# First cross attention in halves of TensorE's array, the last key behind all groups' values, probabilities normalised ahead of their transposes

## The chip, the cores and the metric

The kernel runs on one core of a Trainium2 chip. A core has TensorE (PE, with its weight loads shown apart as PEld), VectorE (DVE), ScalarE (ACT), GpSimd (POOL) and SyncE (SP), which issues DMAs; each engine has its own program in the same kernel, and they wait for each other by semaphores. The metric is the device time of one execution in microseconds.

## The reference

The program is a two-layer network on 64 batches of 32 tokens of 256 features, with a context of 257 rows of 256 features for each batch. Each layer has a cross attention to the context, a second sequence layer and a mixture of experts; the whole reference has six such sublayers. The change touches the first one alone:

```python
x = x + _L0_xattn_ref(_layernorm(x), ctx_1024, ctx_1024, Wq, b_q, Wk, b_k, Wv, b_v, Wo, b_o)

D, H, DH = 256, 16, 16
Q = (q @ Wq + b_q).reshape(B, Tq, H, DH)          # Tq = 32
K = (k @ Wk + b_k).reshape(B, Tk, H, DH)          # Tk = 257
V = (v @ Wv + b_v).reshape(B, Tk, H, DH)
scores = jnp.einsum('bthd,bshd->bhts', Q, K) / jnp.sqrt(jnp.float32(DH))
P = jax.nn.softmax(scores, axis=-1)
out = jnp.einsum('bhts,bshd->bthd', P, V).reshape(B, Tq, D)
return out @ Wo + b_o
```

## The kernel before

The sublayers run one after the other. The first is `cross_attention_0`, in three stages, each its own block with a barrier behind it: `project_queries`, the loop over the batches (its tiles begin with cross_in in the profile), and `project_rows` (cross_out).

The 16 heads of 16 features lie in four groups of four heads, so a group has 64 features; two groups share one of the two chunks of 128 features (KT = 2). For one batch the four heads of a group and their 32 queries make 128 rows of scores.

In the loop the order of the work is written out by hand on each engine, two batches in a turn (`turn`), with the next batch's first part (`nxt`) between the parts of this one (`t`). TensorE's order for a turn is: `front(nxt)`, the keys and values of the next context, 12 matmuls each, as three fp32r products of high and low parts (L1346, L1354); `transposes(t)`, the probabilities of the first 256 keys in eight transposes (L1378); the scores of groups 0 and 1 of the next batch (L1368); `end_transpose(t)`, the 257th key's (L1385); `values(t)`, eight fp32 products of two instructions each, into a bank of 128 rows by 256 features (L1393), with the 257th key added by one product of four rows (L1397); then the scores of groups 2 and 3.

A score is a product over all 128 features of a chunk. To keep the heads apart, GpSimd makes a copy of the queries for every head of the chunk with the other heads' features set to zero (`q_own`, L1317). It is 128x512 for a batch, and ScalarE and VectorE split it into a high and a low part (L1444, L1512). In the values the turned probabilities are the stationary operand (128 columns) and the group's 64 features of `v` stream past it.

VectorE takes each score's maximum (L1523), ScalarE the exponential with its row sum (L1456). The probabilities are not normalised: after the values, VectorE takes the reciprocal of the sums (L1529) and multiplies it in while it writes `attended_rows`, in four operations (L1536). There are two banks for scores, so groups 2 and 3 wait for the exponentials of groups 0 and 1. Between these ScalarE casts the context after next (L1439) and VectorE takes its low part (L1502), in that order on each engine's queue.

The 257th key's values of all batches are computed at the start (L1331). GpSimd clears `v_end` (L1307), four DMAs from SyncE place each group's part into it (L1298), and TensorE waits for these (`end_placed`) ahead of its first projection.

`project_rows` loads its weights, transposes the attended rows on TensorE (L1202), adds the value bias on ScalarE (L1227), multiplies by the output weights (L1215) and adds to X on VectorE (L1235), while GpSimd adds the output's bias to X (L1193).

Of the kernel before, what the change touches and what calls it, by code (L numbers as in the profile page):

```python
# [15 lines left out]
F32R = mybir.dt.float32r  # L16
ALU = mybir.AluOpType
# [4 lines left out]
CTX = 257  # L22
# [1109 lines left out]
def project_queries(nc, A, XT, Q, stage, weights, bias):  # L1132

    NB = 512
    with Space(nc, stage) as sp:
# [3 lines left out]
        loaded, made, copied = (sp.sem(n) for n in ("loaded", "made", "copied"))  # L1139
# [29 lines left out]
def project_rows(nc, stage, X, rows, ident, weights, bias_in, bias_out):  # L1169

    AHEAD, NB = 2, 4
    with Space(nc, stage) as sp:
        w = sp.sb("w", [P, KT, D])
        b_in = sp.sb("b_in", [P, KT])
        b_out = sp.sb("b_out", [P, D])
        rows_t = [sp.sb(f"rows_t{s}", [P, KT, P]) for s in range(NB)]
        ps_t = [sp.ps(f"ps_t{s}", [P, BANK]) for s in range(NB)]
        ps_y = [sp.ps(f"ps_y{s}", [P, BANK]) for s in range(NB)]
        loaded, bias_loaded, biased, turned, copied, made, added = (
            sp.sem(n) for n in ("loaded", "bias_loaded", "biased", "turned", "copied", "made", "added"))  # L1180
        with sp.block() as block:

            @block.sync
            def _(sync):
                sync.dma_start(w[:, :, :], weights).then_inc(loaded, 16)
                sync.dma_start(b_in[:, :], bias_in).then_inc(loaded, 16)
                sync.dma_start(b_out[:, :], bias_out.to_broadcast([P, D])).then_inc(bias_loaded, 16)

            @block.gpsimd
            def _(pool):  # L1190
                pool.wait_ge(bias_loaded, 16)
                for t in range(TILES):
                    nc.gpsimd.tensor_tensor(X[:, t, :], X[:, t, :], b_out[:, :], ALU.add).then_inc(biased, 1)  # L1193

            @block.tensor
            def _(pe):

                def turn(t):
                    if t >= NB:
                        pe.wait_ge(copied, KT * (t - NB + 1))  # L1200
                    for c in range(KT):
                        last = nc.tensor.transpose(ps_t[t % NB][:, c * P:(c + 1) * P], rows[:, t, c * P:(c + 1) * P], ident[:, :])  # L1202
                    last.then_inc(turned, 1)

                for t in range(AHEAD):
                    turn(t)
                pe.wait_ge(loaded, 32)
                for t in range(TILES):
                    if t + AHEAD < TILES:
                        turn(t + AHEAD)  # L1210
# [1674 lines left out]
```

## Time and profile before

| | |
|---|---|
| time, median of 3 runs (lowest, highest) | 3416.25 us (3412.93, 3418.78) |
| the profiled execution's time; its span | 3415.43 us; 3413.7 us |
| PE busy over the span; PEld; DVE; ACT; POOL | 85%; 69%; 59%; 49%; 33% |
| values L1393, x1024: PE busy; mean of a load | 129.5 us; 194 ns |
| scores L1368, x768: PE busy; mean of a load | 126.0 us; 189 ns |
| query copies L1317, x64, on POOL: busy | 67.1 us |
| output of the values L1536, x256, on DVE: busy | 56.5 us |

Matmuls are pipelined, so their own lengths overlap; the distance between the starts of two groups tells how long one takes on the engine. In the timeline a row is a run of like instructions: its start, the time from the first's start to the last's end, the engine, the line, the operation, the output and inputs, the number of instructions, and in brackets how long the engine was idle before and what ended that. "issue" is idle time in which the engine waited for nothing that the profile shows.

### The profile page before, as it was taken

The numbers are of one execution on the slowest core, as the hardware profiler recorded it, in microseconds if no ns is written. First come the engines' busy times: TensorE is split into PE (matmuls) and PEld (weight loads), VectorE is DVE, ScalarE is ACT, GpSimd is POOL, SyncE is SP. The second block draws the span as 40 slices with busy tenths as digits, with TensorE's granted clock in tenths as the row PEclk, the third lists the DMA queues.
The fourth block names the chain that finished last, engine by engine and source line by source line (L and its number), as shares of the span: only waits on it lengthen the run. The fifth ranks groups of instructions, "written<-read, shape, count | busy, mean of one in ns | idle before, by whom it ended". The sixth has DMA issues, their size and how long they took to land. (4 is left out here: it accounts for less than half of the span.)

```text
span 3413.7 us, 62807 instructions
## 1 busy us (share of the span) xinstructions
PE 2894.4 (85%) x20071; PEld 2352.8 (69%) x20071; DVE 2002.1 (59%) x4263; ACT 1689.1 (49%) x3898; POOL 1123.7 (33%) x1053
## 2 busy tenths in 40 slices
PE   5999999663299999489999999997768968887998
PEld 3999998552166666377878787886357726766887
DVE  2565564565633333367676676765288648855776
ACT  3666665431022222166666666675467546743332
POOL 2111111102133333245454544431077517730110
PEclk8999999885599999799999999999889989997999
DMA  1111110001266666321111111110000000000001
GB/s 51 31 34 34 31 34 23 14 2 40 73 199 200 198 200 197 139 65 53 58 56 56 57 54 57 54 50 15 19 1 1 1 0 1 1 1 24 23 23 34
DMA packets 114918, 187.88 MB, mean 55 GB/s; under 512 B 21282, under 2 KB 75876, under 8 KB 114164
## 3 DMA queue, kind: packets, MB, share of 16 engines
q1 hardware_dynamic: 95458, 129.27, 12.0%
q0 software_dynamic: 15360, 48.25, 5.1%
q10 hardware_dynamic: 3986, 8.83, 0.7%
q8 instruction: 72, 1.18, 0.1%
q14 instruction: 42, 0.34, 0.0%
HBM read 147.53 MB, written 38.70 MB: 55 GB/s over the span
## 5 line engine op out<-in xcount | busy, mean ns | idle before, releaser
L2605 POOL TENSOR_TENSOR mamba_scan_inp<-mamba_dtu,mamba_scan_b_all 128x512 f32<-128x512 f32 x256 | 319.8, 1273 | 104.2 <-ACT mamba_scan_b_all L2622 50.9
L2730 DVE TENSOR_TENSOR_SCAN mamba_scan_h<-mamba_scan_dec,mamba_scan_inp 128x512 f32<-128x512 f32 x256 | 298.2, 1207 | 29.0 <-ACT mamba_scan_dec L2629 26.1
L711 POOL DMA_INDIRECT chosen_rows<-table,top_slots x192 | 181.7, 946 | 284.2 <-DVE chosen_y L821 243.0
L1838 PE MATMUL cross_ps_s<-cross_kv_t,cross_q_keys 128*128 128x290 f32 x1536 | 254.3, 307 | 21.1 <-ACT cross_kv_t L2020 15.5
L1838 PEld LDWEIGHTS cross_ps_s<-cross_kv_t,cross_q_keys 128*128 128x128 f32 x1536 | 222.6, 191 | 53.0 <-issue 22.1
L2044 ACT ACTIVATE cross_probs<-cross_ps_s,cross_row 128x289 f32<-128x289 f32 x256 | 128.4, 502 | 189.8 <-DVE cross_row L2239 189.6
L1872 PE MATMUL cross_ps_z<-cross_probs_t,cross_kv 128*128 128x512 f32 x768 | 220.9, 410 | 1.1
L2629 ACT ACTIVATE mamba_scan_dec<-mamba_dt,mamba_decay 128x496 f32<-128x496 f32 x256 | 173.3, 679 | 82.0 <-DVE mamba_scan_h L2730 81.9
L361 PE MATMUL moe_experts_pair<-moe_experts_x,moe_experts_wgu 128*128 128x512 f32 x816 | 199.5, 394 | 15.5 <-POOL moe_experts_wd L337 15.5
L1317 POOL TENSOR_TENSOR cross_in_q_own<-cross_Q,cross_in_own 128x512 f32<-128x512 f32 x64 | 67.1, 1049 | 433.1 <-DVE cross_in_q L1512 433.1
L821 DVE TENSOR_SCALAR chosen_y<-chosen_ps_y,chosen_rows 128x256 f32<-128x256 f32 x192 | 81.1, 477 | 208.8 <-PE chosen_ps_y L751 208.8
L2675 PE MATMUL mamba_scan_ps_y<-ident,mamba_scan_weighed 128*128 128x128 f32 x1536 | 195.8, 278 | 0.0
L2670 PE MATMUL mamba_scan_ps_t<-ident,mamba_scan_h 128*128 128x128 f32 x1024 | 154.7, 285 | 42.9 <-ACT mamba_scan_weighed L2637 32.5
L751 PE MATMUL chosen_ps_y<-chosen_wd,chosen_hidden 128*128 128x256 f32 x768 | 181.3, 386 | 5.7 <-DVE chosen_hidden L831 1.4
L2675 PEld LDWEIGHTS mamba_scan_ps_y<-ident,mamba_scan_weighed 128*128 128x128 f32 x1536 | 185.2, 195 | 0.0
L751 PEld LDWEIGHTS chosen_ps_y<-chosen_wd,chosen_hidden 128*128 128x128 f32 x768 | 140.6, 190 | 60.0 <-issue 43.5
L361 PEld LDWEIGHTS moe_experts_pair<-moe_experts_x,moe_experts_wgu 128*128 128x128 f32 x816 | 150.2, 190 | 44.3 <-POOL moe_experts_wd L337 15.7
L1456 ACT ACTIVATE cross_in_probs<-cross_in_ps_s,cross_in_row 128x257 f32<-128x257 f32 x256 | 118.0, 464 | 116.1 <-DVE cross_in_row L1523 116.0
L785 ACT COPY chosen_x_t<-chosen_ps_x 128x384 f32<-128x384 f32 x128 | 55.1, 482 | 241.4 <-PE chosen_ps_x L735 241.4
L2670 PEld LDWEIGHTS mamba_scan_ps_t<-ident,mamba_scan_h 128*128 128x128 f32 x1024 | 115.5, 144 | 80.5 <-ACT mamba_scan_weighed L2637 47.8
L1523 DVE TENSOR_REDUCE cross_in_row<-cross_in_ps_s 128x1 f32<-128x257 f32 x256 | 100.3, 425 | 102.7 <-PE cross_in_ps_s L1368 102.7
L1872 PEld LDWEIGHTS cross_ps_z<-cross_probs_t,cross_kv 128*128 128x128 f32 x768 | 137.9, 191 | 28.7 <-DVE cross_probs_t L2230 7.7
(331 smaller groups left out, 7035.6 us busy)
## 6 DMA issues: line engine op xcount, KB each, us to landing
chosen_wgu<-in_L_ffn_up SPq DMA_DIRECT2D x64, 384.0 KB, 3.7
y_rows<-chosen_y SPq DMA_DIRECT2D x64, 384.0 KB, 2.4
cross_in_ctx_t<-in_ctx_t SPq DMA_DIRECT2D x64, 257.0 KB, 2.7
cross_raw<-in_ctx SPq DMA_DIRECT2D x64, 256.0 KB, 2.8
cross_kv_tail<-tail_parts SPq DMA_DIRECT2D x64, 99.0 KB
chosen_wd<-in_L_ffn_down SPq DMA_DIRECT2D x64, 96.0 KB
tail_parts<-cross_latent_parts SPq DMA_DIRECT2D x48, 128.0 KB
moe_experts_wgu<-in_L_ffn_up SPq DMA_DIRECT2D x17, 256.0 KB, 2.6
```

The lines of the kernel that those rows point to most:

```text
L361: last = nc.tensor.matmul(pair[n % 2][:, half, :], wgu_parts[s][a][:, k, col:col + FP], x[b][:, k, q * NB:(q + 1) * NB], start=(k == 0 and ...
L711: nc.gpsimd.indirect_dma_start(rows[e % 4][:, r, :], None, table[:, :], bass.IndirectOffsetOnAxis(ap=slots[:, e, r:r + 1], axis=0)).then_i ...
L751: last = nc.tensor.matmul(ps_y[:, r, :], hidden[s % 2][:, j, r * P:(r + 1) * P], wd[s][:, j, :], start=(j == 0), stop=(j == 1))
L1456: nc.scalar.activation(probs[s][:, g, :], ps_s[g % 2][:, 0:CTX], ACT.Exp, bias=row[s][:, 0, g:g + 1], accum_out=row[s][:, 1, g:g + 1]).the ...
L1838: last = nc.tensor.matmul(ps_s[:, g % 2, 0:COLS], q_keys[a][:, c, s4, g * P:(g + 1) * P], kv_t[s2][b][:, c, :], start=(c == 0 and a + b == 0),
L1872: nc.tensor.matmul(ps_z[:, c, :], kv_parts[s4 % 2][a][:, n, c * P:(c + 1) * P], probs_t[b][:, n, :], start=(n == 0 and a + b == 0), stop=F ...
L2044: nc.scalar.activation(probs[s2][:, g, 0:KEYS], ps_s[:, g % 2, 0:KEYS], ACT.Exp, bias=row[s2][:, 0, g:g + 1], accum_out=row[s2][:, 1, g:g ...
L2605: nc.gpsimd.tensor_tensor(inp[c][:, :], dtu[:, c, q * NQ:(q + 1) * NQ], b_all[s][:, :], ALU.mult).then_inc(fed, 1)
L2629: nc.scalar.activation(dec[c % 2][:, :].rearrange("p (b s) -> p b s", s=SEQ)[:, :, 1:], steps[:, :, 1:], ACT.Exp, scale=decay[:, c, bass.d ...
L2670: last = nc.tensor.transpose(ps_t[b % 2][:, c * P:(c + 1) * P], h[s][c][:, b * P:(b + 1) * P], ident[:, :])
L2675: last = nc.tensor.matmul(ps_y[:, b, c * P:(c + 1) * P], weighed[b][:, c * P:(c + 1) * P], ident[:, :], start=False, stop=False, skip_grou ...
L2730: v.tensor_tensor_scan(h[s][c][:, :], dec[c % 2][:, :], inp[c][:, :], 0.0, ALU.mult, ALU.add).then_inc(scanned, 1)
```

## The change

- A score is now a product over the 64 features of its group, in a half of the array's rows, and two groups of a chunk go in turn into two banks. The copy of the queries has only four heads, 128x256 for a batch.
- In the values the group's 64 features of `v` are the stationary operand and the turned probabilities stream past, so the output has features in rows (a half of the partitions for each group) and heads and queries in columns. All eight products come before the 257th key's, which is two products now; its four rows are copied by GpSimd for each batch (`v_end_now`).
- The probabilities are multiplied by the reciprocals of their sums on GpSimd ahead of the transposes (`normalise`), in two pieces of two groups; the reciprocals come after each pair of exponentials.
- VectorE picks each head's own features out of the output by a mask (`select`) and sums over the heads, into `attended_t`, which has features in rows. So the output projection needs no transposes.
- `v_end` is cleared during `project_queries`; the output's weights and biases are loaded in the loop's stage; TensorE no longer waits for `end_placed`, GpSimd's copy does.

```diff
# project_queries
+            if to_zero is not None:
+                @block.gpsimd
+                def _(pool):
+                    nc.gpsimd.memset(to_zero, 0.0).then_inc(zero_set, 1)
# project_attended, in place of project_rows (no transposes, no loads)
+            @block.scalar
+            def _(act):
+                for q in range(TILES // CHUNK):
+                    cut = slice(q * CHUNK * P, (q + 1) * CHUNK * P)
+                    for c in range(KT):
+                        nc.scalar.activation(rows_t[:, c, cut], rows_t[:, c, cut], ACT.Identity, bias=b_in[:, c:c + 1]).then_inc(shifted, 1)
...
+                    if t % CHUNK == 0:
+                        pe.wait_ge(shifted, KT * (t // CHUNK + 1))
# cross_attention_0: SyncE
-                    sync.dma_start(own[:, :], A["own4"]).then_inc(loaded, 16)
+                    for r in range(2):
+                        sync.dma_start(own[r * W:(r + 1) * W, :], A["own4"][r * W:(r + 1) * W, r * HPG:(r + 1) * HPG]).then_inc(own_loaded, 16)
                     for s in range(2):
                         sync.dma_start(ctx_t[s][:, :, :], A["ctx_t"][s]).then_inc(ctx_loaded[s], 16)
+                    sync.dma_start(w_out[:, :, :], A["L0_xattn_Wo"]).then_inc(out_loaded, 16)
+                    sync.dma_start(b_v[:, :], A["L0_xattn_b_v"]).then_inc(out_loaded, 16)
+                    sync.dma_start(b_out[:, :], A["L0_xattn_b_o"].to_broadcast([P, D])).then_inc(out_loaded, 16)
                     sync.wait_ge(end_copied, 1)
-                    sync.wait_ge(zeroed, 1)
# GpSimd
-                    nc.gpsimd.memset(v_end[:, :, :], 0.0).then_inc(zeroed, 1)
...
+                    def normalise(t, i, s):
+                        s = s % 2
+                        pool.wait_ge(end_placed, 64)
+                        pool.wait_ge(attended, t + 1)
+                        nc.gpsimd.tensor_copy(v_end_now[s][:, :], v_end[:, bass.ds(t, 1), :].rearrange("g o d -> g (o d)")).then_inc(end_row, 1)
+                        for r in range(2):
+                            pool.wait_ge(summed, t * 2 + (r + 1))
+                            nc.gpsimd.tensor_tensor(
+                                probs[s][:, 2 * r:2 * r + 2, :], probs[s][:, 2 * r:2 * r + 2, :],
+                                row[s][:, 2, 2 * r:2 * r + 2].rearrange("p (g o) -> p g o", o=1).to_broadcast([P, 2, CTX]),
+                                ALU.mult).then_inc(normed, 1)
+
+                    pipelined(pool, BATCH, mask, normalise)
# TensorE
-                    pe.wait_ge(end_placed, 64)
-                    pe.wait_ge(zeroed, 9)
+                    pe.wait_ge(zeroed, 8)
...
+                        pe.wait_ge(exps, t * GROUPS + (2 * r + 2))
                         for a, b in PRODUCTS:
-                            last = nc.tensor.matmul(ps_s[g % 2][:, 0:COLS], q_parts[s][a][:, g * HPG // HPC, at:at + P],
-                                                    k_parts[s][b][:, g * HPG // HPC, :], start=(a + b == 0), stop=(b == 1))
-                        last.then_inc(scored, 1)
+                            for half in range(2):
+                                part = slice(half * W, (half + 1) * W)
+                                last = nc.tensor.matmul(ps_s[half][:, 0:COLS], q_parts[s][a][part, r, :], k_parts[s][b][part, r, :],
+                                                        start=(a + b == 0), stop=(b == 1))
+                                if b == 1:
+                                    last.then_inc(scored, 1)
 
                     def transposes(t, s):
                         s = s % 2
-                        pe.wait_ge(exps, t * GROUPS + (GROUPS + 2))
+                        pe.wait_ge(normed, t * 2 + 2)
...
                     def values(t, s):
                         s = s % 2
+                        pe.wait_ge(extracted, t + 1)
                         pe.wait_ge(t_copied, t * (FULL + 1) + 2 * (FULL + 1) - 1)
-                        pe.wait_ge(extracted, t + 1)
-                        for n in range(FULL):
-                            for g in range(GROUPS):
-                                nc.tensor.matmul(ps_o[:, g * W:(g + 1) * W], probs_t[:, n, g * P:(g + 1) * P],
-                                                 v[s][:, n, g * W:(g + 1) * W], start=(n == 0 and g == 0), stop=False,
-                                                 skip_group_check=True)
+                        for half in range(2):
+                            for c in range(KT):
+                                g = 2 * c + half
+                                for n in range(FULL):
+                                    nc.tensor.matmul(ps_o[half * W:(half + 1) * W, c * P:(c + 1) * P], v[s][:, n, g * W:(g + 1) * W],
+                                                     probs_t[:, n, g * P:(g + 1) * P], start=(n == 0 and c == 0), stop=False,
+                                                     skip_group_check=True)
                         pe.wait_ge(t_copied, t * (FULL + 1) + 2 * (FULL + 1))
+                        pe.wait_ge(end_row, t + 1)
+                        for c in range(KT):
+                            last = nc.tensor.matmul(ps_o[:, c * P:(c + 1) * P], v_end_now[s][:, c * P:(c + 1) * P], end_t[:, :],
+                                                    start=False, stop=True, skip_group_check=True)
+                        last.then_inc(attended, 1)
# VectorE, in place of front and back
+                    def invert(t, s, r):
+                        dve.wait_ge(exps, t * GROUPS + (2 * r + 4))
+                        nc.vector.reciprocal(row[s][:, 2, 2 * r:2 * r + 2], row[s][:, 1, 2 * r:2 * r + 2]).then_inc(summed, 1)
+                    def extract(t):
+                        dve.wait_ge(attended, t + 3)
+                        dve.wait_ge(picked, t + 1)
+                        nc.vector.tensor_tensor(
+                            selected[:, :, :, :], ps_o[:, 0:KT * P].rearrange("p (c h q) -> p c h q", c=KT, h=HPG),
+                            select[:, :].rearrange("p (c h o) -> p c h o", c=1, o=1).to_broadcast([P, KT, HPG, SEQ]),
+                            ALU.mult).then_inc(extracted, 1)
+                    def gather_heads(t):
+                        dve.wait_ge(extracted, t + 2)
+                        nc.vector.tensor_reduce(attended_t[:, :, bass.ds(t * SEQ, SEQ)], selected[:, :, :, :].rearrange("p c h q -> p c q h"),
+                                                AX.X, ALU.add).then_inc(picked, 1)
...
+                            if k < steps:
+                                parts_low(nxt, nk)
+                                maxima(nxt, nk, (0, 1))
+                                invert(nxt, nk, 0)
+                                if steps == 2:
+                                    split_ctx(i * 2 + (k + 2), k)
+                                maxima(nxt, nk, (2, 3))
+                            extract(t)
+                            if k < steps:
+                                invert(nxt, nk, 1)
+                            gather_heads(t)
```

## Rows read from the trace of the kernel before

**Rows 1.** Windows: PE, PEld, DVE, ACT, POOL busy us (count); PEclk; DMA.

```profile
200.00:400.00 200.00, 200.00 (x1565) 184.88 (x1565) 119.15 (x323) 136.64 (x397) 26.23 (x25) 1.00 0.12 33
```

**Rows 2.** Timeline (start us, length us, engine): transposes of batches 0 and 62.

```profile
76.18 0.89 PEld L1378 LDWEIGHTS cross_in_ps_t<-ident,cross_in_probs 128*128 128x128 f32 x8
...
575.74 0.90 PEld L1378 LDWEIGHTS cross_in_ps_t<-ident,cross_in_probs 128*128 128x128 f32 x8
```

**Rows 3.** Timeline: one batch of the loop over the batches.

```profile
308.97 0.69 DVE L1512 TENSOR_TENSOR cross_in_q<-cross_in_q_own,cross_in_q 128x512 fp32r<-128x512 f32 x1
...
309.84 1.05 POOL L1317 TENSOR_TENSOR cross_in_q_own<-cross_Q,cross_in_own 128x512 f32<-128x512 f32 x1 [6.98 <-DVE cross_in_q L1512]
...
309.88 0.90 PEld L1378 LDWEIGHTS cross_in_ps_t<-ident,cross_in_probs 128*128 128x128 f32 x8
...
310.67 1.08 ACT L1464 COPY cross_in_probs_t<-cross_in_ps_t 128x512 f32<-128x512 f32 x2
...
310.83 0.78 PEld L1368 LDWEIGHTS cross_in_ps_s<-cross_in_k,cross_in_q 128*128 128x128 f32 x6
...
311.80 1.86 PEld L1393 LDWEIGHTS cross_in_ps_o<-cross_in_v,cross_in_probs_t 128*128 128x128 f32 x16 [0.16 <-ACT cross_in_probs_t L1464]
...
311.97 0.26 ACT L1466 COPY cross_in_end_t<-cross_in_ps_t 4x128 f32<-4x128 f32 x1 [0.22 <-PE cross_in_ps_t L1385]
...
313.04 0.60 ACT L1439 CAST cross_in_ctx<-cross_in_ctx_t 128x514 fp32r<-128x514 f32 x1
...
313.68 0.69 DVE L1502 TENSOR_TENSOR cross_in_ctx<-cross_in_ctx_t,cross_in_ctx 128x514 fp32r<-128x514 f32 x1 [1.39 <-ACT cross_in_ctx L1439]
...
313.73 0.29 PEld L1397 LDWEIGHTS cross_in_ps_o<-cross_in_v_end,cross_in_end_t 4*128 4x128 f32 x2
...
314.36 0.77 PEld L1368 LDWEIGHTS cross_in_ps_s<-cross_in_k,cross_in_q 128*128 128x128 f32 x6 [0.33 <-issue]
...
315.02 0.79 DVE L1523 TENSOR_REDUCE cross_in_row<-cross_in_ps_s 128x1 f32<-128x257 f32 x2 [0.65 <-PE cross_in_ps_s L1368]
...
315.06 1.50 PEld L1346 LDWEIGHTS cross_in_ps_k<-cross_in_ctx,cross_in_w 128*128 128x128 f32 x12
...
315.72 0.17 DVE L1529 RECIPROCAL cross_in_row<-cross_in_row 128x4 f32<-128x4 f32 x1
...
316.30 0.20 ACT L1456 ACTIVATION_READ_ACCUMULATOR cross_in_probs<-cross_in_ps_s,cross_in_row 128x1 f32 x1
```

**Rows 4.** Timeline, PE: matmuls in halves of the array in layer 1's cross attention.

```profile
1510.23 1.16 PE L1912 MATMUL cross_ps_s<-cross_q_t,cross_wk_t 64*128 64x128 f32 x16
...
1522.60 3.71 PE L1927 MATMUL cross_ps_x<-cross_z_t,cross_wv 128*64 128x128 f32 x64
```

**Rows 5.** Timeline, PE: matmuls in column quarters, in layer 0's self attention.

```profile
710.09 1.15 PE L979 MATMUL self_ps_qv<-self_w,XT 128*32 128x64 f32 x64
```

**Rows 6.** Lines, POOL: one line's count, busy us and mean ns, then idle time.

```profile
L1748 POOL TENSOR_TENSOR cross_kv<-cross_kv,cross_affine 128x512 f32<-128x512 f32 x64 | 82.1, 1283 | 91.4 <-DVE cross_kv L2219 91.4
...
L2464 POOL TENSOR_TENSOR mamba_in_xc<-mamba_dt,mamba_in_xc 128x1024 f32<-128x1024 f32 x8 | 22.9, 2858 | 36.3 <-DVE mamba_in_xc L2541 36.3
```

**Rows 7.** Timeline: the start of the loop's stage.

```profile
46.33 13.74 POOL L1307 MEMSET cross_in_v_end<- 4x16384 f32 x1 [44.84 <-POOLq L1140]
...
55.57 1.29 DVE L1502 TENSOR_TENSOR cross_in_ctx<-cross_in_ctx_t,cross_in_ctx 128x514 fp32r<-128x514 f32 x2
...
64.45 2.92 PE L1346 MATMUL cross_in_ps_k<-cross_in_ctx,cross_in_w 128*128 128x258 f32 x12 [11.40 <-DMA cross_in_v_end<-cross_in_v_end_rows]
```

**Rows 8.** Timeline: the output projection.

```profile
591.21 0.34 SPq L1185 DMA_DIRECT2D cross_out_w<-in_L_xattn_Wo  x1
...
594.77 2.08 PE L1215 MATMUL cross_out_ps_y<-cross_out_w,cross_out_rows_t 128*128 128x256 f32 x4
...
611.30 2.76 PE L1215 MATMUL cross_out_ps_y<-cross_out_w,cross_out_rows_t 128*128 128x256 f32 x12
...
614.10 0.42 DVE L1235 TENSOR_TENSOR X<-X,cross_out_ps_y 128x256 f32<-128x256 f32 x1 [0.44 <-PE cross_out_ps_y L1215]
```

More of the change, by code:

```diff
@@ L1129, with project_queries @@
 SUBLAYERS[1] = self_attention
-def project_queries(nc, A, XT, Q, stage, weights, bias):
+def project_queries(nc, A, XT, Q, stage, weights, bias, to_zero=None):
     NB = 512
@@ L1166, in _, with project_attended @@
                                              bias=b[:, m:m + 1]).then_inc(copied, 1)
-def project_rows(nc, stage, X, rows, ident, weights, bias_in, bias_out):
-    AHEAD, NB = 2, 4
+def project_attended(nc, stage, X, rows_t, w, b_in, b_out):
+    NB = 4
+    CHUNK = 4
     with Space(nc, stage) as sp:
[L1173 to L1177, printed above, removed]
@@ L1178, in project_rows @@
         ps_y = [sp.ps(f"ps_y{s}", [P, BANK]) for s in range(NB)]
-        loaded, bias_loaded, biased, turned, copied, made, added = (
-            sp.sem(n) for n in ("loaded", "bias_loaded", "biased", "turned", "copied", "made", "added"))
+        shifted, biased, made, added = (sp.sem(n) for n in ("shifted", "biased", "made", "added"))
         with sp.block() as block:
[L1183 to L1187, printed above, removed]
@@ L1195, in _ @@
             @block.tensor
             def _(pe):
[L1198 to L1207, printed above, removed]
@@ L1414, in turn @@
                             if k < steps:
-                                scores_of(nxt, nk, range(2))
+                                score(nxt, nk, 0)
                             end_transpose(t, k)
@@ L1518, in front, with maxima @@
                                                            ).then_inc(k_low if c == KT - 1 else dve_acc, 1)
-                        for g in range(GROUPS):
-                            if g == 2 and not (isinstance(t, int) and t in (0, BATCH - 1)):
-                                split_ctx(t + 1, s + 1)
+                    def maxima(t, s, groups):
+                        for g in groups:
                             dve.wait_ge(scored, t * GROUPS + (2 * GROUPS + g + 1))
-                            nc.vector.tensor_reduce(r[:, 0, g:g + 1], ps_s[g % 2][:, 0:CTX], AX.X, ALU.max, negate=True
+                            nc.vector.tensor_reduce(row[s][:, 0, g:g + 1], ps_s[g % 2][:, 0:CTX], AX.X, ALU.max, negate=True
@@ new lines, in _, with turn @@
+                    dve.wait_ge(select_made, 1)
+                    def turn(i, steps):
+                        for k in range(2):
+                            t, nxt, nk = i * 2 + k, i * 2 + (k + 1), (k + 1) % 2
+                            if k < steps:
[9 more added lines that the diff above has]
+                            gather_heads(t)
@@ L1546 @@
+                    with dve.Fori(0, BATCH // 2 - 1) as i:
+                        turn(i, 2)
+                    turn(BATCH // 2 - 1, 1)
+        project_attended(nc, "cross0_out", X, attended_t, w_out, b_v, b_out)
 SUBLAYERS[0] = cross_attention_0
```

104 lines of the change are left out of this document (42 added, 62 removed).

## The prediction

> **What bounds the kernel now.** I read the windows by stage first. In the middle of the first cross attention TensorE is busy for the whole 200 us, at a granted clock of 1.00 (2.4 GHz), VectorE and ScalarE for some 60 and 70%, GpSimd for an eighth [rows 1]. So this stage is a loop that the order of instructions on TensorE sets. The timeline gave its period: from the transposes of batch 0 at 76.18 to those of batch 62 at 575.74 it is 499.56 us, 8.06 us for a batch [rows 2]. Then I laid one batch out from the start of its transposes, T = 309.88 [rows 3]. The reader is to see two things there. First, TensorE is hardly let wait: transposes at T, two scores at T+0.95, values at T+1.92, the last key at T+3.85, the other two scores at T+4.48, the projections of the next context at T+5.18. Second, beside it runs a chain through the others that is nearly as long. ScalarE copies the turned probabilities (T+0.79 to T+1.87), which releases the values (the row says so: idle 0.16 for that copy), then the turned last key (T+2.09), two exponentials, and the context's cast (T+3.16). VectorE's split of the context follows and ends at T+4.49, and only then come the maxima of the last two scores (T+5.14), their exponentials end at T+6.62, and the transposes of the next batch wait for these.
>
> **The change, part by part.** All durations are from this one profiled execution, 3415.43 us (span 3413.7 and 1.7 around it); the median of the runs is 3416.25, 0.8 above, so the sum holds for both.
>
> *Values.* Eight fp32 products are 16 instructions. Now each takes 0.12, as long as a load of 128 columns: 1.93 us from 311.80 to 313.73 [rows 3]. After, each loads 64 columns, streams 128, and writes a half of the output's partitions. That shape stands in the trace: 64 of them took 3.71 us, 58 ns each, with the halves in turn [rows 4]. Sixteen make 0.93, a gain of 1.0 on TensorE. But here the order is eight of one half, then eight of the other. Column quarters in runs of four took 1.15 for 64, so 72 ns for each quarter's own instruction of 64 columns, where 58 is what 64 columns cost a half alone [rows 4, 5]: runs cost little. I take 0.93. The Trainium skill speaks against this: in TensorE: Matmul & The Clock Gate, Part 3 (The mechanism), it has matmuls start and end strictly in program order. By that the second half could begin only behind the last of the first, and it is my first rival.
>
> *Scores.* Twelve instructions of 128 rows become twelve of 64, in row halves in turn, to two banks. Sixteen of such a shape took 1.16, 72 ns each with the last one's run-out, where a whole-array score takes 0.13 [rows 3, 4]. So two scores fall from 0.78 to some 0.4, twice in a batch. Fp32r in row halves isn't in the trace; between no gain (0.78) and half I take half, as the fp32 row.
>
> *Last key.* Two instructions become four of half the columns: 0.63 as before, with the gap of 0.33 that follows it and stays [rows 3]. It is the trace's price where the shape of the array in use changes; the change adds such places before and behind the scores and the values, and I put 0.1 on each (between 0 and 0.33).
>
> *Normalising.* It moves from the output (four operations on VectorE) to the probabilities, ahead of the transposes, on GpSimd: two multiplications of 128x514 in place. That is a new link in the chain: exponentials, reciprocal, GpSimd, transposes. A multiplication of 128x512 with broadcast operands takes 1.05 [rows 3]; with two full operands 1.28, and one of 1024 elements 2.86, so 1.43 for 514 [rows 6]. One operand here is broadcast along its innermost axis, as in the 1.05, which I take; 1.43 is the other end. The first pair is multiplied during the values and hidden. Only the second is on the path: behind the transposes that wait for it stand the first scores, the last key's transpose and the values, and so ScalarE's copies. GpSimd has 1.05 + 1.05, half a mask and a small copy to do in 7.5 us.
>
> *VectorE and ScalarE.* Query mask, cast and subtraction halve (their elements do), the four output operations become a masked multiplication and a sum over heads. All of it lies beside TensorE's projections; the multiplication, queued ahead of the second reciprocal, has the 0.7 us in which that waits for its exponential. If that cover were gone it would add 0.4 to the chain.
>
> *The loop's new sum.* TensorE's way from T to the last maxima: values still at T+1.92, as ScalarE's copies are unchanged (so the first scores' gain is given back there), 0.93 values, 0.63 last key, 0.66 from score to maximum: T+4.14. The other way, through VectorE's split: T+4.49 as now, or about 0.2 sooner, as the last key's transpose stands behind shorter scores. It is later, so the maxima start at T+4.3 to T+4.5. From there: 1.48 to the end of the last exponential (315.02 to 316.50), 0.05 and 0.17 for the reciprocal, 0.18 for the hand-over to GpSimd (309.66 to 309.84), 1.05, and 0.1 to TensorE: 3.03 [rows 3]. The period is 7.33 to 7.53. I take 7.5, as each added change of shape can only lengthen it. TensorE's own queue (last scores from T+3.48, then 24 projection instructions at 0.125) is through at T+7.1, so it waits some 0.4. The gain is 62 x 0.56 = 34.7.
>
> *Start.* The clearing of the last key's rows, 13.74 us on GpSimd, holds up their placing and the first projection until 64.45 [rows 7]. It moves into the query projection, which uses no GpSimd, and the placing is now waited for only by GpSimd's first copy. SyncE issues one more load ahead of the contexts (the mask in two pieces) and three ahead of the placing, some 0.4 us each by the later row of such an issue [rows 8]; the contexts had landed before ScalarE came to them. The projection can begin once the first context is split, 55.57 + 0.69 = 56.3: 8.2 gained.
>
> *Output.* The stage ran from 591.21 to 614.52 [rows 8]. Its 32 transposes and the wait for its weights go; these load in SyncE's queue behind the first contexts, where the small delay of the placing is off the path. Two shifts on ScalarE, 1.3 us, then sixteen tiles: three at the pace at which the stage's products begin after TensorE's wait for the weights (2.08 for four instructions, twice the later 0.92, so the lower level, 1.2 GHz), thirteen at 0.86 to 0.92 a tile, and an addition: about 610.5. Gain 4.0. The last batch, outside the loop, gets the new link (+1.5) and values that are shorter by 1.0 or more: I put nothing on it.
>
> *Sum.* 34.7 + 8.2 + 4.0 = 46.9: 3415.4 - 46.9 = 3368.5.
>
> **The rivals.**
> Halves in program order: values take 15 x 0.116 = 1.74, the maxima start at T+4.95, the period is 7.98, gain 5 + 12.2: 3398. For it: the runs of eight. Against: the quarters, which in strict order would have taken 16 x 3 x 0.058 = 2.8, not 1.15 [rows 5].
> GpSimd at its dearer rows, 1.28 to 1.43: period 7.73 to 7.88, 3383 to 3392. For it: all plain two-operand rows. A gap of 0.33 at each added change of shape comes to the same (period 7.87, 3391).
> TensorE's way alone decides (the split comes soon enough, the projections hide the rest): period 7.17, 3348.
> GpSimd becomes the bound: the new multiplication costs twice the mask's, 2.10, in place and beside VectorE's subtraction. Period 8.55, +30 - 12: 3433. From 1.92 on the kernel is slower by over 0.2%. For it: no row has this very form; against: in-place rows at 1.28.
> The change doesn't do in the loop what it says (what TensorE saves is all waited out again, against the two ways above): only start and output remain, 3403.
>
> **How the numbers follow.** Forecast 0.54, program order 0.12, dearer GpSimd or changes of shape 0.17, loop unchanged 0.06, better 0.05, GpSimd the bound 0.06. All the poor cases but the last are faster, since start and output carry 12 us by themselves, more than the 0.2% (7 us) that a measurement here can tell from no change. The range 3346 to 3399 takes in all but the unchanged loop and the slower one, with some width for misread hand-overs. Faster 0.89, within 0.2% 0.05, slower 0.06.
>
> **What would show it.** Right: batches 7.5 us apart; the values' 16 loads in about 0.9 us; TensorE idle for GpSimd before the transposes; GpSimd's multiplication at 1.05; the first projection near 56. Wrong: values near 1.7 us (program order), GpSimd over 1.4, or the transposes never waiting for it.

## The result, and the profile after

The changed kernel takes 3397.25 us (median of 5 runs, 3394.25 to 3402.02) against 3413.43 for the kernel before beside it: a ratio of 0.995, 95% interval 0.9935 to 0.9964. So it is faster, by 16 us where 47 were forecast. The profiled execution of it is the longest of the five, 3402.02 us (span 3400.2), so the spans of the two traces differ by 13.5 us, not 16.

| | before | after |
|---|---|---|
| PE busy over the span; PEld; DVE; ACT; POOL | 85; 69; 59; 49; 33% | 84; 68; 60; 50; 37% |
| transposes of batch 0, start | 76.18 [rows 2] | 70.54 |
| transposes of batch 62, start | 575.74 [rows 2] | 568.76 |
| output stage, last addition, start | 614.10 [rows 8] | 601.88 |

The loop hardly moved. From batch 0 to batch 62 it took 499.56 us and takes 498.22, 8.04 a batch for 8.06, where 7.5 was forecast. The start gives 5.6 us and everything from the transposes of batch 62 on gives 5.2 (601.88 - 568.76 = 33.12, before 38.36). First the windows, as in [rows 1], of the same 200 us of after:

```profile
200.00:400.00 200.00, 187.91 (x1620) 162.76 (x1618) 139.49 (x299) 136.85 (x400) 78.54 (x100) 1.00 0.13 33
```

TensorE, which had no idle time, now idles 12 us of the 200, at the same granted clock of 1.00. Which wait that is, the view of waits of the same stretch says (total us, times, longest; it is that of the weight loads, which run ahead of the matmuls, so it is longer than the 12):

```profile
PEld cross_in_ps_k L1345 <- DVE cross_in_ctx L1505: 17.2, 25, 0.7
```

Once in each batch the projections wait 0.7 us for VectorE's split of the context, the subtraction that leaves its low part. One batch of the timeline, against [rows 3] (T = 311.68; the last two rows are cut off where the view ends):

```profile
311.68 0.90 PEld L1379 LDWEIGHTS cross_in_ps_t<-ident,cross_in_probs 128*128 128x128 f32 x8
...
312.79 0.43 PEld L1368 LDWEIGHTS cross_in_ps_s<-cross_in_k,cross_in_q 64*128 64x128 f32 x6 [0.21 <-issue]
...
313.59 1.34 PEld L1396 LDWEIGHTS cross_in_ps_o<-cross_in_probs_t,cross_in_v 128*64 128x64 f32 x16 [0.15 <-ACT cross_in_probs_t L1467]
...
314.82 0.62 ACT L1442 CAST cross_in_ctx<-cross_in_ctx_t 128x514 fp32r<-128x514 f32 x1
314.96 0.17 DVE L1533 RECIPROCAL cross_in_row<-cross_in_row 128x2 f32<-128x2 f32 x1 [0.76 <-ACT cross_in_probs L1459]
315.10 0.52 PEld L1402 LDWEIGHTS cross_in_ps_o<-cross_in_end_t,cross_in_v_end_now 4*128 4x128 f32 x4 [0.17 <-issue]
...
315.21 1.04 POOL L1318 TENSOR_TENSOR cross_in_probs<-cross_in_probs,cross_in_row 128x514 f32<-128x514 f32 x1 [2.65 <-DVE cross_in_row L1533]
315.47 1.33 DVE L1505 TENSOR_TENSOR cross_in_ctx<-cross_in_ctx_t,cross_in_ctx 128x514 fp32r<-128x514 f32 x1 [0.34 <-ACT cross_in_ctx L1442]
315.74 0.42 PEld L1368 LDWEIGHTS cross_in_ps_s<-cross_in_k,cross_in_q 64*128 64x128 f32 x6
...
316.72 0.41 DVE L1528 TENSOR_REDUCE cross_in_row<-cross_in_ps_s 128x1 f32<-128x257 f32 x1
316.85 0.30 PEld L1345 LDWEIGHTS cross_in_ps_k<-cross_in_ctx,cross_in_w 128*128 128x128 f32 x2 [0.69 <-DVE cross_in_ctx L1505]
```

The reader is to see four things. First, the split starts at T+3.79, as before, but takes 1.33 us instead of 0.69: 0.26 before it starts, GpSimd has begun its first multiplication, and the split ends 0.55 after that one's end (316.80 and 316.25). Second, behind the split come both the last scores' maxima (T+5.04, forecast at T+4.3 to T+4.5) and the projections (T+5.17; before, at T+5.18). Third, the values take 1.51 us (313.59 to 315.10, with a gap of 0.17), not 0.93. Fourth, the transposes do not wait for GpSimd, though that had been forecast as the wait that remains.

### The profile page after: what moved, and what is told of

It is laid out like the page before. It is cut to its first block and busy times, and to the rows that moved or that the text cites. A ratio compares the mean times of both kernels' runs of the same rounds, so it can differ in the third digit from the quotient of the medians.

```text
span 3400.2 us, 63093 instructions
## 1 busy us (share of the span) xinstructions
PE 2862.3 (84%) x20167; PEld 2297.8 (68%) x20167; DVE 2053.6 (60%) x4200; ACT 1683.2 (50%) x3874; POOL 1259.9 (37%) x1245
## 5 line engine op out<-in xcount | busy, mean ns | idle before, releaser
L1318 POOL TENSOR_TENSOR cross_in_probs<-cross_in_probs,cross_in_row 128x514 f32<-128x514 f32 x128 | 133.6, 1044 | 316.6 <-DVE cross_in_row L1533 316.6
L2272 DVE TENSOR_REDUCE cross_row<-cross_ps_s 128x1 f32<-128x289 f32 x256 | 114.7, 449 | 68.1 <-PE cross_ps_s L1871 68.0
```

Of the source, the lines that this page charges most:

```text
L1318: nc.gpsimd.tensor_tensor(probs[s][:, 2 * r:2 * r + 2, :], probs[s][:, 2 * r:2 * r + 2, :], row[s][:, 2, 2 * r:2 * r + 2].rearrange("p (g ...
```

## The experiments

The theory after reading this, called hold below: a multiplication of GpSimd on operands in SBUF, the memory in which the kernel's ordinary tiles lie, holds up VectorE's subtraction of two SBUF operands, and the longer split takes from the loop what TensorE saved. Rivals: the values' slow order is what the loop pays for, or something else, such as TensorE's work in halves of the array, makes the split long.

**First multiplication behind the split.** GpSimd waits for the split before its first multiplication.

```
 for r in range(2):
     pool.wait_ge(summed, t * 2 + (r + 1))
+    if r == 0 and t is not the last batch:
+        pool.wait_ge(ctx_low, t + 2)
```

> The changed kernel with one wait more: GpSimd starts its first multiplication of a batch only once VectorE has finished the split of the next context. Theory (hold): VectorE's subtraction with two SBUF inputs takes 1.33 us in the changed kernel, against 0.69 before, because GpSimd's multiplication runs beside it; and the loop's period is the way from the transposes over the copies, the two exponentials, the cast and this split into the next projection. Then the split falls to 0.69, the next bound is TensorE's own way through the values at 1.5 us (last scores 4.06 us behind the transposes, projections at 4.7, 2.9 us of them), the period falls from 8.03 to 7.6 us and the time by some 26 us to 3371. Rival (array halves): VectorE is slow here for another reason, such as TensorE reading in halves, and the loop is TensorE's own: the split stays at 1.33, the period at 8.03 or above, the time at 3397 or more.

Measured: 3374.34 us (3373.11 to 3375.09), 0.9885 of the kernel before [0.9868, 0.9901], so an added wait saves some 23 us on the changed kernel (26 were expected). Timeline:

```profile
301.66 1.09 PE L1381 MATMUL cross_in_ps_t<-ident,cross_in_probs 128*128 128x128 f32 x8
...
305.54 0.69 DVE L1507 TENSOR_TENSOR cross_in_ctx<-cross_in_ctx_t,cross_in_ctx 128x514 fp32r<-128x514 f32 x1 [0.34 <-ACT cross_in_ctx L1444]
305.77 0.62 PE L1370 MATMUL cross_in_ps_s<-cross_in_k,cross_in_q 64*128 64x258 f32 x6
306.32 1.70 PE L1347 MATMUL cross_in_ps_k<-cross_in_ctx,cross_in_w 128*128 128x258 f32 x12
306.38 1.04 POOL L1320 TENSOR_TENSOR cross_in_probs<-cross_in_probs,cross_in_row 128x514 f32<-128x514 f32 x1 [3.76 <-DVE cross_in_ctx L1507]
...
309.35 0.87 PE L1381 MATMUL cross_in_ps_t<-ident,cross_in_probs 128*128 128x128 f32 x6
```

The split is back at 0.69, the projections follow the scores without idle time, and the period is 7.69 (309.35 - 301.66). Hold stands.

**Halves in turn.** The values' loops are `for c, for n, for half`, so that the instructions of the halves come in runs of two instead of eight.

```
-for half in range(2):
-    for c in range(KT):
-        for n in range(FULL):
+for c in range(KT):
+    for n in range(FULL):
+        for half in range(2):
```

> The changed kernel with the values' eight products in turns of the two halves in place of four and four. In the changed kernel their 16 weight loads take 1.34 us; the halves lay beside each other only for the middle of it. Theory (hold): the values fall to about 0.9 to 1.0 us, the last scores start 0.5 us sooner, and nothing else moves, since the next projection waits for VectorE's split: period 8.03, time 3397 within 5. Rival (TensorE sets the loop, the values are what was mis-sized): the period falls by 0.5 us, the time by 31 us to 3366.

Measured: 3420.49 us (3413.92 to 3425.16), ratio 1.002 [1.0008, 1.0032]: slower than the kernel before, where 3397 within 5 had been expected. The values did nearly what was expected of them, and the split behind which all waits did not change; but the granted clock fell. Timeline, and the window that answers to [rows 1]:

```profile
300.60 1.09 PE L1396 MATMUL cross_in_ps_o<-cross_in_probs_t,cross_in_v 128*64 128x128 f32 x16
301.62 0.71 PE L1402 MATMUL cross_in_ps_o<-cross_in_end_t,cross_in_v_end_now 4*128 4x128 f32 x4
...
302.44 1.33 DVE L1505 TENSOR_TENSOR cross_in_ctx<-cross_in_ctx_t,cross_in_ctx 128x514 fp32r<-128x514 f32 x1 [0.34 <-ACT cross_in_ctx L1442]
303.83 1.72 PE L1345 MATMUL cross_in_ps_k<-cross_in_ctx,cross_in_w 128*128 128x258 f32 x12 [0.94 <-DVE cross_in_ctx L1505]
```

```profile
200.00:400.00 200.00, 176.75 (x1560) 152.68 (x1556) 134.78 (x288) 131.71 (x384) 76.20 (x96) 0.96 0.11 32
```

The values take 1.02 (300.60 to 301.62), the wait in front of the projections grows by nearly as much (on their loads from 0.69 to 1.15), and over these 200 us the clock is 0.96 instead of 1.00. The loss is not spread evenly: 44 of the first 62 batches take 8.0 to 8.1 us, as in the changed kernel, and 18 take 9.5 to 9.6, together 524.96 from batch 0 to batch 62, 27 more than there. Windows of two neighbours, one of each kind:

```profile
281.08:289.13 8.05, 7.08 (x68) 6.07 (x66) 5.63 (x14) 5.50 (x16) 3.20 (x5) 1.00 0.11 33
289.13:298.68 9.55, 8.58 (x68) 7.57 (x67) 6.55 (x15) 5.50 (x16) 4.04 (x6) 0.82 0.10 28
```

The same number of matmuls (68) takes 1.5 us more at a granted clock of 0.82. Whether the clock is the whole of the loss, the filled wait below tells.

**Both.** The two edits together.

> Both edits of the two runs before. Theory (hold): the split at 0.69, the values near 0.9; the split, which ends 4.48 us behind the transposes, again releases the projections at 4.53, and these take 2.87: period 7.4 us, time 3358. Under the rivals it equals the better of the two single runs.

Measured: 3356.31 us (3348.89 to 3359.67), ratio 0.983 [0.9813, 0.9846]. The period is 7.40, and the projections still wait for the split, 0.6 us at most (27 waits, 14.3 us in 200). So the values' order is worth 18 us once the split is short, and less than nothing before.

**A spare multiplication in the kernel before.** To see the hold without halves of the array: GpSimd multiplies a spare tile of 128x514 once a batch, released by ScalarE's cast, as the split is.

```
+pool.wait_ge(ctx_high, t + 3)
+nc.gpsimd.tensor_tensor(spare, spare, factor (broadcast), ALU.mult)
```

> The kernel before with one useless GpSimd multiplication of 128x514 in a spare tile for each batch, started when ScalarE's cast of the context is done, so beside VectorE's split of that context. TensorE's work, all shapes and all data are as before. Theory (hold): the split goes from 0.69 to 1.3 us; it then ends within 0.05 us of the moment at which the maxima and the next projection want it, so the period grows by no more than 0.1 us (up to 6 us in all). Rival (array halves): the split stays at 0.69.

Measured: one run, 3406.73 us (the kernel before beside it: median 3411.97, 3403.81 to 3421.04). The expectation missed. Timeline:

```profile
306.30 0.69 DVE L1515 TENSOR_TENSOR cross_in_ctx<-cross_in_ctx_t,cross_in_ctx 128x514 fp32r<-128x514 f32 x1 [1.39 <-ACT cross_in_ctx L1452]
...
306.34 1.55 POOL L1329 TENSOR_TENSOR cross_in_spare<-cross_in_spare,cross_in_factor 128x514 f32<-128x514 f32 x1 [5.48 <-ACT cross_in_ctx L1452]
```

The split kept its 0.69 and the multiplication took 1.55 instead of 1.04. It had started 0.04 later, and it ended 0.90 after the split (307.89 against 306.99). The hold is mutual: here VectorE started first and kept its time, and GpSimd paid.

**GpSimd first, with a multiplication and with a copy.** The same kernel with the spare work released by the second exponential, some 0.4 us ahead of the split; a multiplication of 128x771, or a copy, which has one operand in SBUF.

```
-pool.wait_ge(ctx_high, t + 3)
+pool.wait_ge(exps, t * GROUPS + 2 * GROUPS)
-nc.gpsimd.tensor_tensor(spare, spare, factor (broadcast), ALU.mult)
+nc.gpsimd.tensor_copy(spare[:, 3:6, :], spare[:, 0:3, :])      # in the second kernel only
```

> The kernel before with a spare multiplication on GpSimd (128x771, two operands in SBUF, result unused) in each batch, released by the second exponential, some 0.5 us ahead of VectorE's split; TensorE, ScalarE and SyncE untouched. Hold theory: the multiplication takes 1.5 us undisturbed, VectorE's split starts within it and ends 0.55 us after it, so 1.5 to 1.6 instead of 0.69 us; the projections wait 0.2 us more, one run some 3413 to 3428. Rival, the long split of the changed kernel comes from TensorE in halves or from ScalarE and not from GpSimd: the split stays at 0.69.

> As the one before, but what GpSimd does ahead of VectorE's split is a copy (128x771, one operand in SBUF) in place of the multiplication. If only an instruction with two operands in SBUF holds the split, it stays at 0.69 us beside the copy; if any GpSimd instruction on SBUF does, it ends 0.55 us after the copy, at 1.2 to 1.6 us.

Measured, one run each: 3430.28 us, a little above the 3413 to 3428 expected, and 3416.94 (the kernel before: median 3411.87, 3406.36 to 3421.45). Timeline of the one with the multiplication, then of the one with the copy:

```profile
309.28 1.47 POOL L1329 TENSOR_TENSOR cross_in_spare<-cross_in_spare,cross_in_factor 128x771 f32<-128x771 f32 x1 [5.29 <-ACT cross_in_probs L1469]
309.75 1.55 DVE L1515 TENSOR_TENSOR cross_in_ctx<-cross_in_ctx_t,cross_in_ctx 128x514 fp32r<-128x514 f32 x1 [1.39 <-ACT cross_in_ctx L1452]
```

```profile
313.36 0.83 POOL L1330 COPY cross_in_spare<-cross_in_spare 128x771 f32<-128x771 f32 x1 [5.75 <-ACT cross_in_probs L1467]
313.71 1.02 DVE L1513 TENSOR_TENSOR cross_in_ctx<-cross_in_ctx_t,cross_in_ctx 128x514 fp32r<-128x514 f32 x1 [1.40 <-ACT cross_in_ctx L1450]
```

In a loop without a single instruction in halves the split takes 1.55 behind the multiplication: it ends at 311.30, 0.55 after GpSimd's 310.75, the same 0.55 as in the changed kernel. Behind the copy it ends at 314.73, 0.54 after 314.19. So the hold needs no halves on TensorE, and an operation of GpSimd with one operand in SBUF holds the split as well; the expectation had left that open. The loop itself goes from 8.06 to 8.22 us a batch with the multiplication, 10 us in all, and stays at 8.06 with the copy: a held split costs time only as far as it ends after the moment at which it is wanted. It ends at T+5.29 (T = 306.01) in the one and at T+4.80 (T = 309.93) in the other, and the projections of the kernel before begin at T+5.18. The other 8 us of the single run with the multiplication are not explained.

The Trainium skill has this, in SBUF — State Buffer, section Who interferes with whom: an instruction of VectorE with two inputs in SBUF contends with one of GpSimd that reads SBUF, and the order of issue decides which of them waits. The traces agree in both orders (0.69 with 1.55; 1.33 with 1.04). By the Trainium skill's rule on the same page (Summary: rules for kernel authors), that the second to issue is blocked until the first ends, the split of the changed kernel would last 0.78 to GpSimd's end and its own 0.69, so 1.47 as an estimate; the trace has 1.33.

The two operands in SBUF matter. VectorE's low part of the keys has one operand in PSUM, the memory of the tiles that TensorE's products go to (`ps_`). It is two instructions. In the kernel before the first begins 0.13 ahead of GpSimd's query copy and the second within it (309.71 and 310.12; the copy runs from 309.84 to 310.89, [rows 3]). In the kernel with the multiplication GpSimd is idle at that moment. The two take 0.88 in both, so neither waits:

```profile
309.71 0.88 DVE L1516 SCALAR_TENSOR_TENSOR cross_in_k<-cross_in_ps_k,cross_in_b_k,cross_in_k 128x257 fp32r<-128x257 f32 x2
```

```profile
313.99 0.88 DVE L1529 SCALAR_TENSOR_TENSOR cross_in_k<-cross_in_ps_k,cross_in_b_k,cross_in_k 128x257 fp32r<-128x257 f32 x2
```

The copy kept its 1.05 as well. In the kernel with the multiplication, where it begins during the held split (310.71), it takes 1.50.

**Split and cast ahead.** ScalarE casts the context one batch earlier, so that VectorE can split it between the first maxima and the first reciprocal, where GpSimd has nothing to multiply. No wait is added.

```
 # ScalarE
 exp(nxt, nk, range(2))
-split_ctx(i * 2 + (k + 2), i + 1, k)
+split_ctx(i * 2 + (k + 3), i + (k + 1), nk)
 # VectorE
 maxima(nxt, nk, (0, 1))
-invert(nxt, nk, 0)
 split_ctx(i * 2 + (k + 2), k)
+invert(nxt, nk, 0)
```

It ran with the values as the change has them, and with the halves in turn.

> The changed kernel with ScalarE's cast of the context one batch earlier and VectorE's split put between the first two maxima and the first reciprocal, where GpSimd multiplies nothing; the order of the values as in the changed kernel. Hold theory: the split takes 0.69 us again although no wait was added on GpSimd, the projections follow the last scores without idle time, the period is 4.5 (transposes to end of the scores) + 2.87 = 7.4 us, the time 3397 - 62 x 0.63 = 3358 (3350 to 3366). Rival, the gain of the first experiment came from the later multiplication itself and not from the shorter split (fewer collisions of TensorE or ScalarE with GpSimd): then the split at another place gives less, a period of 7.7 to 8.0 and 3374 to 3397.

> As the kernel with the split ahead, and the values' matmuls take their halves in turn. Hold theory with the values at 0.85 us: scores of the last groups 0.7 us earlier, projections at the transposes + 3.8, transposes again at + 6.7 to 7.1 us; time 3320 to 3341 if the granted clock stays at 1.00. Rival, softmax chain: maxima, exponentials, reciprocal and multiplication after the last scores end later than the projections and hold the transposes, period 7.2 to 7.4, 3346 to 3358. Rival, clock: TensorE idles at these waits, its clock is granted below 1.00 as in the experiment with the halves in turn alone, and the time is over 3360.

Measured: 3376.28 (3372.28 to 3378.33), ratio 0.9886 [0.9865, 0.9908], and 3348.22 (3342.14 to 3350.56), 0.9803 [0.9784, 0.9822]. Timeline of the second:

```profile
300.95 0.86 PEld L1379 LDWEIGHTS cross_in_ps_t<-ident,cross_in_probs 128*128 128x128 f32 x8
...
303.48 0.68 DVE L1507 TENSOR_TENSOR cross_in_ctx<-cross_in_ctx_t,cross_in_ctx 128x514 fp32r<-128x514 f32 x1
...
304.57 1.04 POOL L1318 TENSOR_TENSOR cross_in_probs<-cross_in_probs,cross_in_row 128x514 f32<-128x514 f32 x1 [2.65 <-DVE cross_in_row L1535]
...
305.12 1.50 PEld L1345 LDWEIGHTS cross_in_ps_k<-cross_in_ctx,cross_in_w 128*128 128x128 f32 x12
...
308.17 0.86 PEld L1379 LDWEIGHTS cross_in_ps_t<-ident,cross_in_probs 128*128 128x128 f32 x8
```

In both the split is short and TensorE waits for no engine in the loop: its own work is the bound, 7.69 us a batch with runs of eight (transposes at 300.24 and 307.93) and 7.22 with halves in turn. Both times lie above what was expected and in the range of a rival (3374 to 3397, and 3346 to 3358 for the softmax chain), but the rivals' reasons are not what the traces show. In the first, GpSimd's multiplication is back at its old place, right behind the first reciprocal, and the period is the 7.69 of the added wait all the same, so it is the short split and not the later multiplication that gives the time. In the second, no wait for GpSimd stands ahead of the transposes. The expectation's sum was short: it took 4.5 us from the transposes to the projections and 2.87 from there to the next transposes, where the first of the two has 4.66 and 3.04.

**Filling the wait.** The kernel with the halves in turn (split held), with six matmuls of 128x258 on TensorE ahead of the wait for the split; what they write is overwritten.

```
+pe.wait_ge(k_low, t + 1)
+for _ in range(6):
+    nc.tensor.matmul(ps_k[:, 0, 0:COLS], w_parts[0][:, 0, 0:P], w_parts[0][:, 0, 0:COLS], start=True, stop=True)
 front(nxt, ni, nk)
```

> The kernel with the halves in turn (VectorE's split still held), with six more matmuls of 128x258 on TensorE in each batch, written over at once, in the time in which it waits for that split. Clock theory: the kernel with the halves in turn lost to the changed kernel only because TensorE, idle 1.15 us a batch, was granted 0.93 to 0.97; with 0.75 us of that filled the clock is 1.00 again, the period stays 8.0 because the held split sets it, and more work gives less time: 3397 (3390 to 3403) against 3420. Rival, the loss came from the order of the halves itself: the time stays at 3415 to 3425 or rises by what the six add beyond the wait.

Measured: 3399.41 us (3396.83 to 3400.64), 21 us less than without them. The window:

```profile
200.00:400.00 200.00, 198.51 (x1767) 170.11 (x1768) 139.53 (x299) 136.70 (x399) 78.59 (x99) 1.00 0.12 33
```

More work takes less time: TensorE is busy 198.51 of 200 us instead of 176.75 and is granted 1.00 instead of 0.96, and the period is 8.04 from batch 0 to batch 62 (498.76 us), none of them over 8.1. So the loss of the halves in turn was one of the clock.

**Runs of four.** The kernel with the split ahead, values in the order `for c, for half, for n`.

> The kernel with the split ahead, with the values' instructions in runs of four of one half (runs of eight took 1.58 us for the sixteen matmuls, runs of two 1.09). TensorE has no idle time in either, so the period shows the values alone: 7.69 with runs of eight, 7.21 with runs of two. Theory that a half begins only when the other half's run is nearly issued: in between, 1.25 to 1.35 us, period 7.37 to 7.47, 3357 to 3364. Rival, runs as short as four already overlap whole: 1.09 and 7.21, 3348. Rival, the order of operands (loads changing between runs) sets it and not the run's length: 1.58 again, 3376.

Measured: 3345.52 us (3343.24 to 3345.69), 0.9798 [0.9782, 0.9815], the lowest of all and not to be told from runs of two. The rival was right: runs of four overlap nearly whole, with 1.07 us for the values (runs of two 1.02, runs of eight 1.51). Windows of the values alone, of the changed kernel and then of this one (length; PE busy and instructions in flight in it, PEld):

```profile
305.55:306.05 0.50, 0.49 (x4) 0.49 (x5) 1.00 0.00 0
306.05:306.50 0.45, 0.45 (x10) 0.45 (x9) 1.00 0.00 0
306.50:307.15 0.65, 0.65 (x8) 0.40 (x4) 1.00 0.00 0
```

```profile
303.00:303.50 0.50, 0.47 (x8) 0.47 (x9) 1.00 0.00 0
303.50:304.20 0.70, 0.67 (x12) 0.43 (x8) 1.00 0.00 0
```

In runs of eight the first half of the array works alone for 0.5 us (four instructions), then both for 0.45, then the second alone. In runs of four there are eight in the same first 0.5 us: the second half is under way although a whole run of the first stands ahead of it. Why runs of eight hold the second half back and runs of four do not, no run shows.

**The start undone.** The changed kernel with the clearing of the last key's rows, and TensorE's wait for their placing, back at the start of the cross attention.

```
+nc.gpsimd.memset(v_end[:, :, :], 0.0).then_inc(zeroed, 1)      # GpSimd, first
+sync.wait_ge(zeroed, 1)                                          # before the placing
+pe.wait_ge(end_placed, 64)                                       # before the first projection
```

> The changed kernel with its start undone: the last key's rows are cleared on GpSimd at the start of the cross attention, their placing waits for that, and TensorE for the placing. The first projection begins 8.0 us later again (64.4 for 56.5). If the 8.0 stand to the end, 3405; if 2.4 of them are lost again to TensorE at its low clock before the second batch, as the traces say, the transposes of batch 0 come 5.6 later and the time is 3403 (3402 to 3404). Rival, the loop takes the start up (waits for VectorE's split absorb it): 3397 to 3399.

Measured: 3401.97 us (3397.5 to 3403.31), 0.9965 [0.9951, 0.9979], so 4.7 us above the changed kernel's median, with runs of each that spread over 6 to 8 us. The trace shows where it lies. Timeline:

```profile
73.10 2.58 PEld L1348 LDWEIGHTS cross_in_ps_k<-cross_in_ctx,cross_in_w 128*128 128x128 f32 x12
...
77.48 0.90 PEld L1382 LDWEIGHTS cross_in_ps_t<-ident,cross_in_probs 128*128 128x128 f32 x8
```

The transposes of batch 0 are 6.9 later than with the change's start (70.54), not 5.6, and those of batch 62 are still 6.9 later (575.66 against 568.76): the start stands to the end of the loop, which doesn't take it up. Against the kernel before (76.18) the transposes of batch 0 are 1.3 late, though the first projection began at 64.06, 0.4 sooner. From that projection to the transposes it is 11.73 us in the kernel before, 13.42 here and 14.05 in the changed kernel. So of the 2.3 us that the changed kernel loses there, 1.7 are also lost with the old start, so they come with the loop's new work: TensorE is through sooner with the first scores of batch 0, idles longer for their exponentials (2.31 us here, 1.53 before), and the twelve products of the next keys then take 2.87 where they took 1.62. In the changed kernel the granted clock from 64.4 to 71 is 0.51, the level of 1.2 GHz; in the kernel before, from 72.5 to 76.3, it is 1.00.

## Why the prediction missed

*The step that failed: "The other way, through VectorE's split: T+4.49 as now".* The working priced VectorE and GpSimd each by itself. It kept the split at 0.69, taken from a trace in which GpSimd does nothing at that moment [rows 3], and called GpSimd's first multiplication "hidden", as it runs during TensorE's values. It runs beside VectorE's split too. Only one rival set the two side by side, and there GpSimd was to pay (2.10) and not the split. The new work was put just where the critical link of the other way was, and the link got 0.64 longer: it ends at T+5.12. The same working let the projections begin behind the scores and forgot that they read the split; at 0.69 that would have cost nothing (T+4.49 and 2.9 make 7.4, under the 7.5). The held split is worth 0.34 us a batch (8.03 to 7.69, shown by the first multiplication behind the split and by the split ahead), 21 us in 62 batches.

*The term that was mis-sized: values at 0.93.* They take 1.51. The mechanism was neither that of the forecast nor the rival's 1.74 in program order, but lay between them, nearer to the rival's. The row for "runs cost little" was one of runs of four [rows 5]; the change has runs of eight, and four is the longest that was seen to overlap (1.07). The Trainium skill's rule behind the rival (TensorE: Matmul & The Clock Gate, Part 3, The mechanism: starts strictly in program order) is not borne out here: by it the second half's first could start only behind the first half's fourth, some 0.4 us in, and eight instructions could not be in flight in the first 0.5 us. The mis-size costs 0.49 a batch against runs of two (1.51 and 1.02), but of that 0.4 had been set aside as TensorE's wait for GpSimd, which no trace shows, so of the forecast it takes 0.19 (7.69 against 7.5), 12 us. The two together are 33 us, which is what the loop fell short by.

*What stood.* GpSimd's multiplication was put at 1.05 (1.04 measured), the scores' loads at some 0.4 (0.42), the last key at about 0.63 (315.10 to 315.74), the granted clock at 1.00, and the first projection near 56 (56.46 measured). The gaps where the array's shape changes were 0.17 to 0.21 in the changed kernel, where 0.1 was taken. The output stage was taken at 4.0 and gave 5.5: 591.21 to 614.52 before, 584.52 to 602.30 after, as two of its tiles came at the slow pace (588.03 and 589.74 for the first two additions, then one every 0.86 to 0.92) and not three. Of the signs named for being wrong, one came: the transposes never wait for GpSimd.

*The rivals.* What came true is the last in the list, "what TensorE saves is all waited out again", 3403 at a chance of 0.06; its reason is one that the working had not seen. Program order's 3398 lies nearest to the measured 3397.25, but by luck: its 7.98 a batch came from values of 1.74, and with the split short the values as they are allow 7.69. That the time lies in the stated range, which reaches up to that rival, is luck of the same kind. The rival of TensorE's way was put at 7.17 a batch and 3348 us; with the split ahead and runs of two it is 7.20 on the mean from batch 0 to batch 62 and 3348.22 us. That is close in part by chance, as the 7.17 was added up through the softmax, while in the trace TensorE's own work is the bound; GpSimd's second multiplication ends only 0.13 ahead of the transposes (308.04 and 308.17). So the change could do what was forecast and 20 us more; two orders of instructions stood in the way.

## What to carry to other kernels

Before work is put on GpSimd, list what VectorE does at that moment: an operation of VectorE with two operands in SBUF is no neighbour, and the one that starts second pays nearly the whole remainder of the first. For a row that is taken as evidence of an order, note the length of its runs as well as its shape. An engine freed of work ahead of a wait that doesn't move gains nothing, and TensorE may lose its clock by it, as with the halves in turn (0.96 for 1.00).

## What the runs showed that was not expected

A held instruction does not take its whole length after the hold: the split (0.69 alone) ends 0.54 to 0.55 after GpSimd in three kernels. The query split of the changed kernel, which also falls into a multiplication (310.43 to 311.47), takes 0.90 from 310.85 instead of 0.42. In all six cases the held one grows by the remainder of the other less 0.14 to 0.15: 0.64 for a remainder of 0.78 in the changed kernel, 0.86 for 1.00 and 0.33 for 0.48 behind the spare work, 0.51 for 0.65 and 0.45 for 0.59 where GpSimd was the one held, and 0.48 for 0.62 at the query split.

Six matmuls whose result is thrown away saved 21 us, by keeping TensorE at 1.00 where 23 us of idle time in 200 had left it at 0.96.
